# Count fills on two queues with weight fills inside the chain of count adds, a transposed first product in layer 1's mixture, and row transfers over all 128 partitions

**Trace summary.** How to read it: one execution, slowest core, us unless ns; L and a number is a source line. 1 busy time by engine, 2 the same in 40 slices (tenths; PEclk the granted TensorE clock), 3 DMA queues, 4 the chain that set the end, 5 groups by cost and what they waited for, 6 DMA issues and landing times. The chain is left out here.

```text
span 4683.3 us, 48572 instructions
## 1 busy us (share of the span) xinstructions
PE 3035.3 (65%) x14259; PEld 2225.4 (48%) x14260; DVE 2351.5 (50%) x5039; ACT 553.2 (12%) x1527; POOL 2470.7 (53%) x1832
## 2 busy tenths in 40 slices
PE   1225417510699998058812999996979488883893
PEld 1114205410699987035502888885534233332552
DVE  6999897820599987112226334314243254442004
ACT  0001111110000001011103010003320011111120
POOL 5457777777355555676673000067774277772003
PEclk9996667855899998579956999997989655555896
DMA  9942222241899988356642333330013333333222
GB/s 356 403 106 41 28 27 28 34 77 0 298 380 371 340 304 256 68 115 133 133 108 59 132 136 138 137 112 16 2 57 120 110 105 104 105 103 72 79 102 64
DMA packets 353153, 627.51 MB, mean 134 GB/s; under 512 B 176679, under 2 KB 272903, under 8 KB 327018
## 3 DMA queue, kind: packets, MB, share of 16 engines
q1 hardware_dynamic: 161633, 451.22, 27.4%
q0 software_dynamic: 174320, 121.67, 14.8%
q10 hardware_dynamic: 17040, 52.59, 2.8%
HBM read 479.01 MB, written 145.55 MB: 133 GB/s over the span
## 5 line engine op out<-in xcount | busy, mean ns | idle before, releaser
L795 POOL DMA_INDIRECT weight_cells<-added_weight,added_row x391 | 679.5, 1738 | 520.9 <-DMA weight_cells<-added_weight,added_row 274.1
L449 POOL DMA_INDIRECT count_cells<-cells_count,added_row x391 | 711.5, 1820 | 291.5 <-issue 185.1
L1387 PE MATMUL g_acc<-XN,g_blocks 125*125 125x128 f32 x5000 | 568.0, 275 | 252.5 <-DMA g_blocks<-count_cells 242.7
L1616 POOL DMA_INDIRECT slots_dram<-sort_rec,sort_row x392 | 390.4, 996 | 645.1 <-DVE sort_row L1605 514.6
L1387 PEld LDWEIGHTS g_acc<-XN,g_blocks 125*125 125x125 f32 x5000 | 559.9, 190 | 257.2 <-issue 242.9
L1703 PE MATMUL g_acc<-g_H,g_blocks 125*125 125x256 f32 x2500 | 550.0, 380 | 19.6 <-DMA g_blocks<-weight_cells 19.0
L853 PE MATMUL g3g_pp<-g3g_got,g3g_hot 128*125 128x256 f32 x832 | 456.5, 658 | 122.7 <-DMA g3g_got<-relations,g3g_idx 78.4
L840 POOL DMA_INDIRECT g3g_got<-relations,g3g_idx x416 | 394.4, 948 | 249.7 <-ACT g3g_idx L833 128.7
L1703 PEld LDWEIGHTS g_acc<-g_H,g_blocks 125*125 125x125 f32 x2500 | 470.5, 188 | 91.3 <-issue 19.4
L655 DVE SCALAR_TENSOR_TENSOR same_product<-same_window,cells_id,same_earlier 128x1024 bf16<-128x1024 f32 x392 | 488.9, 1278 | 7.4 <-DMA same_window<-ids_dram 5.3
L1458 DVE SCALAR_TENSOR_TENSOR g_product<-g_ids,cells_id,g_weights 128x1024 bf16<-128x1024 f32 x392 | 480.6, 1281 | 7.8
(11 more groups left out here) (590 smaller groups left out, 4254.7 us busy)
## 6 DMA issues: line engine op xcount, KB each, us to landing
g_blocks<-count_cells SPq DMA_DIRECT2D x100, 1562.5 KB, 10.6
g_blocks<-weight_cells SPq DMA_DIRECT2D x50, 1562.5 KB, 6.6
count_cells<-edges_stripe POOLq DMA_DIRECT2D x25, 1562.5 KB, 46.0
weight_cells<-edges_stripe ACTq DMA_DIRECT2D x25, 1562.5 KB, 44.7
same_window<-ids_dram SPq DMA_DIRECT2D x49, 512.0 KB, 3.7
g_ids<-ids_dram SPq DMA_DIRECT2D x49, 512.0 KB
g_weights<-weights_dram SPq DMA_DIRECT2D x49, 512.0 KB
relations<-g_ys SPq DMA_DIRECT2D x25, 1000.0 KB
```

Of the source, the lines that this page charges most:

```text
L449: pool.indirect_dma_start(out=rows, out_offset=bass.IndirectOffsetOnAxis(ap=g.cell_row[:, t:t + 1], axis=0), in_=g.cell_count[:, t:t + 1], ...
L795: pool.indirect_dma_start(out=rows, out_offset=bass.IndirectOffsetOnAxis(ap=g.cell_row[:, t:t + 1], axis=0), in_=g.cell_weight[:, t:t + 1] ...
L1387: last = nc.tensor.matmul(acc[0:P, i % ACCS, 0:128], blocks[0:P, i % BLOCKS, t * P:(t + 1) * P], rhs[p][:, t, :], start=(t == 0), stop=(t ...
L1616: pool.indirect_dma_start(out=g.slots_dram[:, :], out_offset=bass.IndirectOffsetOnAxis(ap=self.row[:, c:c + 1], axis=0), in_=self.rec[:, c ...
```

**Timings so far.**

- time, median of 3: 4659.56 us (4647.42 to 4669.77)
- the profiled execution: 4685.09 us, span 4683.3 us
- busy: PE, PEld, DVE, ACT, POOL: 65%, 48%, 50%, 12%, 53%

**Task.**

```python
# layer 1, graph part: four convolutions over the same edges, with self loops
def gcn_conv(x, src, dst, W, b, n):
    h = x @ W
    deg = zeros(n).at[dst].add(1.0); dinv = rsqrt(max(deg, 1e-12))
    return segment_sum(h[src] * (dinv[src] * dinv[dst])[:, None], dst, n) + b
# layer 1, feed-forward part: 16 experts, each row goes to its best two
p, e = top_k(softmax(x @ gate_w + gate_b), 2)
y = sum_k p_k * (relu(x @ w1[e_k] + b1[e_k]) @ w2[e_k] + b2[e_k])
x = x + layer_norm(x + y) * gamma + beta
# layer 2, graph part: two convolutions with edge weights
out = segment_sum((x @ W.T)[row] * (dis[row] * ew * dis[col])[:, None], col, n) + b
# layer 3, graph part: one matrix for each of 8 relations
out = segment_sum((x @ W[r].T)[src of edges of type r], dst, n), summed over r
# layer 3, feed-forward part: 8 experts with capacity, each row goes to its best one
```

**Change tried.**

- Filling: three count fills stay on GpSimd's queue, the other 22 go on ScalarE's, which before held the weight fills. The weight fills are issued by GpSimd inside the chain of count adds, two ahead of each window from the second on. All 50 row gathers follow the three fills directly.
- Layer 1's graph part: each load of a block of the count table becomes five loads of 625 columns (2500 bytes per row).
- Weight windows are placed 29, 14 and 6 instead of 27, 19 and 3.
- Layer 1's mixture: the first product is made transposed (w1 stationary, rows moving), so that the bias is one per partition and goes with relu on ScalarE; TensorE's transposes of the hidden rows and VectorE's bias add fall away. w1 is loaded per slot, four slots ahead, and no longer kept.
- Indirect row transfers cover 128 partitions instead of 125, the extra three going to or from spare rows. Row stores and loads of 125 partitions are split in strips of 112 and 13.
- Layer 3's table has the row order node, relation instead of relation, node, so that a partition's store is one stretch of 8 KB instead of eight of 1 KB.

```diff
+STRIPS = ((0, 112), (112, P))
...
+FILLS = 2
+
+
+def add_window(nc, g, pool, w, e):
     rows = g.count_cells.rearrange("r (c a) -> (r c) a", a=1)
     if w == 0:
-        pool.wait_ge(g.counts_filled, 16 * T)
+        pool.wait_ge(g.first_filled, 16 * FIRST_FILLS)
+        pool.wait_ge(g.counts_filled, 16 * (T - FIRST_FILLS))
     pool.wait_ge(g.cells_ready, w + 1)
     if w:
         pool.wait_ge(g.counts_added, 16 * WT * w)
+
+        for j in range(FILLS * (w - 1), min(FILLS * w, T)):
+            pool.dma_start(g.weight_cells[j * 128:(j + 1) * 128, :],
+                           e.stripe[:, e.middle - j * P:e.middle - j * P + N]).then_inc(g.weights_filled, 16)
     for t in range(w * WT, min((w + 1) * WT, EC + 1)):
         pool.indirect_dma_start(out=rows, out_offset=bass.IndirectOffsetOnAxis(ap=g.cell_row[:, t:t + 1], axis=0),
                                 in_=g.cell_count[:, t:t + 1], in_offset=None, compute_op=ALU.add
                                 ).then_inc(g.counts_added, 16)
-def add_windows(nc, g, first, last):
+def add_windows(nc, g, e):
     @g.block.gpsimd
     def _(pool):
-        for w in range(first, last):
-            add_window(nc, g, pool, w)
-        if last == NW:
-            pool.wait_ge(g.counts_added, 16 * (EC + 1))
-
-
-FIRST_FILLS, FIRST_ROWS = 3, 8
+        for w in range(NW):
+            add_window(nc, g, pool, w, e)
+        pool.wait_ge(g.counts_added, 16 * (EC + 1))
+
+
+FIRST_FILLS = 3
...
                 pool.wait_ge(loaded, 96)
                 pool.wait_ge(striped, 1)
                 for j in range(FIRST_FILLS):
-                    fill(j)
+                    pool.dma_start(g.count_cells[j * 128:(j + 1) * 128, :],
+                                   e.stripe[:, MIDDLE - j * P:MIDDLE - j * P + N]).then_inc(g.first_filled, 16)
                 pool.wait_ge(rows_known, 32)
-                for t in range(FIRST_ROWS):
-                    gather_rows(t)
-                pool.wait_ge(ids_stored, 32)
-                for j in range(FIRST_FILLS, T):
-                    fill(j)
-                for t in range(FIRST_ROWS, T):
-                    gather_rows(t)
+                for t in range(T):
+                    for rows, index in ((g.XN, i_dst), (XS, i_src)):
+                        pool.indirect_dma_start(out=rows[:, t, :], out_offset=None, in_=x_dram[:, :],
+                                                in_offset=bass.IndirectOffsetOnAxis(ap=index[:, t:t + 1], axis=0)
+                                                ).then_inc(e.gathered, 16)
...
                 act.wait_ge(e.striped, 1)
-
-                act.wait_ge(g.counts_filled, 16 * T)
-                for j in range(T):
-                    act.dma_start(g.weight_cells[j * 128:(j + 1) * 128, :],
-                                  e.stripe[:, e.middle - j * P:e.middle - j * P + N]).then_inc(g.weights_filled, 16)
+                for j in range(FIRST_FILLS, T):
+                    act.dma_start(g.count_cells[j * 128:(j + 1) * 128, :],
+                                  e.stripe[:, e.middle - j * P:e.middle - j * P + N]).then_inc(g.counts_filled, 16)
...
-EARLY_WINDOWS, MIDDLE_WINDOWS = 27, 46
-
-
-def expert_loads(nc, g, a, c):
-
-    NE, _, F = a["L1_ffn_w1"].shape
-    n = NE // EXPERT_LOADS
-
-    def load(w, name, width):
-        def start(sp):
-            sp.dma_start(w[:, :].rearrange("p (c k n) -> p c k n", c=EXPERT_LOADS, n=width)[:, c],
-                          a[name][c * n:(c + 1) * n].rearrange("e (k p) n -> p (e k) n", p=128)).then_inc(g.w_loaded, 16)
-        return start
-
-    return [load(g.w1, "L1_ffn_w1", F), load(g.w2, "L1_ffn_w2", D)]
+EARLY_WINDOWS, MIDDLE_WINDOWS = 29, 43
...
+PIECE = N // 5
...
-                sp.dma_start(blocks[:, i % BLOCKS, :], g.count_cells[j * 128:(j + 1) * 128, :]).then_inc(loaded[i % BLOCKS], 16)
+                for c in range(0, N, PIECE):
+                    sp.dma_start(blocks[:, i % BLOCKS, c:c + PIECE],
+                                 g.count_cells[j * 128:(j + 1) * 128, c:c + PIECE]).then_inc(loaded[i % BLOCKS], 16)
...
-            nc.vector.scalar_tensor_tensor(out=rec[:, :, 3], in0=rec[:, :, 3], scalar=float(N),
-                                           in1=rec[:, :, 0], op0=ALU.mult, op1=ALU.add)
+            nc.vector.scalar_tensor_tensor(out=rec[:, :, 3], in0=rec[:, :, 0], scalar=8.0,
+                                           in1=rec[:, :, 3], op0=ALU.mult, op1=ALU.add)
...
-        relations = g.relations.rearrange("(r p t) d -> t p r d", r=NR, p=P)
+        relations = g.relations.rearrange("(p t r) d -> t p (r d)", r=NR, p=P)
...
-                    sp.dma_start(relations[bass.ds(i * G + j, 1)].rearrange("a p r d -> p (a r) d"),
-                                 ys[0:P, j, :].rearrange("p (r d) -> p r d", d=D)).then_inc(stored[j], 16)
+                    for lo, hi in STRIPS:
+                        sp.dma_start(relations[bass.ds(i * G + j, 1), lo:hi].rearrange("a p n -> p (a n)"),
+                                     ys[lo:hi, j, :]).then_inc(stored[j], 16)
...
+            def spare_rows(dve):
+
+                nc.vector.tensor_scalar(spare[:, :], g.iota_p[:, :], float(2 * T), float(128 * SLOTS - 2 * T * P), ALU.mult, ALU.add)
+                dve.drain()
+                nc.vector.tensor_scalar(posf[:, :], g.iota[:, 0:2 * T], spare[:, :], None, ALU.add)
...
-                                                out_offset=bass.IndirectOffsetOnAxis(ap=posi[0:P, 2 * t + k:2 * t + k + 1], axis=0),
-                                                in_=g.XN[0:P, t, :], in_offset=None).then_inc(scattered, 16)
+                                                out_offset=bass.IndirectOffsetOnAxis(ap=posi[:, 2 * t + k:2 * t + k + 1], axis=0),
+                                                in_=g.XN[:, t, :], in_offset=None).then_inc(scattered, 16)
...
-            w1f, w2f = g.w1[:, :], g.w2[:, :]
-            b = sb1("b", [128, AHEAD, F + D])
+            w1 = sb1("w1", [128, AHEAD, K2, F])
+            w2f = g.w2[:, :]
+            b = sb1("b", [128, AHEAD, D])
...
+                def load_hidden(e, j):
+                    sp.dma_start(w1[:, j, :, :], a["L1_ffn_w1"][bass.ds(e, 1)].rearrange("a (k p) n -> p (a k) n", p=128)
+                                 ).then_inc(w1_loaded[j], 16)
...
+                        sp.wait_ge(h_made, n + 1)
+                        load_hidden(e[j], j)
+
                         sp.wait_ge(y_put, n + 3)
+                        sp.dma_start(results[bass.ds(n, 1)].rearrange("a p d -> (a p) d"), ys[:, j % 2, :]).then_inc(stored[j % 2], 16)
...
-                def hidden(n, expert, j):
+                def hidden(n, loads, j):
+                    pe.wait_ge(w1_loaded[j % AHEAD], loads * 16)
                     pe.wait_ge(x_read, n + 1)
-                    for k in range(K2):
-                        last = nc.tensor.matmul(pH[:, j % 2, :], xT[:, j % 2, k * 128:(k + 1) * 128],
-                                                w1f[:, bass.ds(expert * (K2 * F) + k * F, F)],
-                                                start=(k == 0), stop=(k == K2 - 1))
+                    for f in range(KF):
+                        for k in range(K2):
+                            last = nc.tensor.matmul(pH[:, j % 2, f * 128:(f + 1) * 128],
+                                                    w1[:, j % AHEAD, k, f * 128:(f + 1) * 128],
+                                                    xT[:, j % 2, k * 128:(k + 1) * 128],
+                                                    start=(k == 0), stop=(k == K2 - 1))
                     last.then_inc(h_made, 1)
...
-                        hidden(n + 1, expert[j + 1], j + 1)
-                        pe.wait_ge(h_put, n + 1)
-                        for k in range(KF):
-                            last = nc.tensor.transpose(pU[:, j % 2, k * 128:(k + 1) * 128], h[:, j % 2, k * 128:(k + 1) * 128], g.ident[:, :])
-                        last.then_inc(h_turned, 1)
+                        hidden(n + 1, i + (1 if j + 1 < AHEAD else 2), j + 1)
                         turn_rows(i + (1 if j + 2 < AHEAD else 2), (j + 2) % AHEAD)
...
-                        act.wait_ge(h_turned, n + 1)
-                        nc.scalar.activation(hT[:, j % 2, :], pU[:, j % 2, :], ACT.Relu).then_inc(h_read, 1)
+                        act.wait_ge(h_made, n + 1)
+                        for f in range(KF):
+                            last = nc.scalar.activation(hT[:, j % 2, f * 128:(f + 1) * 128], pH[:, j % 2, f * 128:(f + 1) * 128],
+                                                        ACT.Relu, bias=row(b1, expert[j], f, f + 1, p=128))
+                        last.then_inc(h_read, 1)
                         read_rows(n + 2, j)
...
-                def put_hidden(n, loads, j):
-                    dve.wait_ge(b_loaded[j], loads * 32)
-                    dve.wait_ge(h_made, n + 1)
```

(65 more changed lines are left out.)

61 lines of the change are left out of this document (30 added, 31 removed).

**Estimate beforehand.** Up to 1195 us GpSimd's chain of count adds was taken to set the time, and PE to bound layer 1's graph part. The terms summed to 190 us, hence 4470; 20 kept for misses gave 4490 us, range 4410 to 4590.

**Effect.** New time over old: 0.9558, so faster.

The changed kernel takes 4456.06 us, the median of four executions (4448.8 to 4458.81), against 4653.49 us before (4647.03 to 4669.77): a ratio of 0.9558, 95% interval 0.953 to 0.9586. The profiled execution of the changed kernel took 4455.88 us.

A forecast was written before the change was run, and what follows sets the result against it.

The forecast's parts named there:

- The fills: GpSimd's count adds before layer 1: first window starts near 150 us, chain ends at 1100 despite 55 us for weight fills; gain 40 us.
- The weight windows beside layer 1: Layer 1's graph part: loads of 2500 bytes per row cut windows from 30.7 to about 21 us; scatter 55 us earlier.
- The mixture: Layer 1's experts: they lose 38.4 us of transposes in PE's stream and some waits; gain 45 us.
- Row transfers around the experts: Layer 1's scatter and gather: a transfer takes 0.95 us over 128 partitions against 1.18 over 125; 12 us gained in each.
- Given back: Between the gather and layer 2: six weight windows instead of three stand there, giving back about 20 us of 124.
- Layer 3's table: Stores of 8.14 us each on SP pace it, against 7.3 us of PE per tile; gain with its tail 35 us.
- the first theory afterwards: Layer 3's table with the old row order, strips kept: stretches of 1 KB make the store slow; +35 to +40 us.
- Layer 3's own row transfers: Layer 3's own scatter and gather: gain 10 us.
- the allowance: Whole kernel: 20 us kept back for misses, making the forecast 4490 us instead of 4470.
- The slower outcome: Whole kernel: fills hold back adds (100 us), piece loads starve PE (100 us), w1 slows experts; about 4700 us, chance 0.04.

**Why the kernel became 4.4% faster, and where the prediction was right and wrong.**

The kernel went from 4653 to 4456 us, and the forecast was 4490 us with a range of 4410 to 4590. The main cause is that GpSimd's chains of small adds wait much less beside bulk transfers (59.65 us once in front of layer 1, 13 us a window during it, now 2 and 6), together with layer 1's experts, where TensorE no longer transposes the hidden rows and then waits for the relu: a slot takes 3.73 us instead of 4.88. Put back alone, the old form of the mixture costs 69 us, whole block loads 55 us, the old order of the fills 48 us, the unsplit transfers over 125 partitions 31 us, and the old row order of layer 3's table 2 us. These add up to 205 us, near the 197 that were gained, but they are not shares of it: the piece loads are worth 55 us with 29 weight windows in front of the scatter, two more than before, the new placement of the windows gives 28 us back, and the faster indirect row transfers were not put back alone. In the traces the scatter of layer 1's rows went from 76 to 62 us from first to last start, the gather of its results from 75 to 69.

- **The fills, forecast 40 us, 56 in the traces.** The mechanism was right: the second window of count adds had started only at 262 us, behind the weight fills, and now starts at 176.6. The forecast took 55 us for the 25 weight fills inside the chain. They cost about 20: windows with fills take 21.1 us each, and all 49 windows together 19.9 on average, against 19.5 with the fills outside. Of the 1.6 us more, 1.5 are the two issues themselves, so the bytes that they move held back the adds by next to nothing. With the fills put back the first block load of layer 1 came 46 us later; no run puts back the other 10 us of this stretch, which probably came with the row gathers over 128 partitions.
- **The weight windows beside layer 1, forecast from 30.7 us to 21 each, and 55 us for an earlier scatter; the scatter came 30 us earlier after layer 1's last block product.** The direction was right: windows took 27.4 and 28.8 us on average in two traces before and take 23.7 now, and the scatter now waits for VectorE and not for the windows. The 55 us were counted from 1950.6 us, the start of the scatter in an execution that lost 25 us just there; in one near the median it starts at 1924.7. With one load per block instead of five the scatter starts 54 us later (1893.5 against 1839.9 us, time +55 us), as 29 windows and not 27 stand in front of it. TensorE was not starved: 480.9 us busy in 500 with the pieces, 482.4 without.
- **The mixture, forecast 45 us, measured 77 us in the experts' stretch and 69 in time.** This is the term that was mis-sized most. The forecast counted the 38.4 us of busy transposes and "some waits", 7 us. A slot went from 4.88 to 3.73 us: 0.44 by the transposes' place in the stream, 0.70 in front of the second product (0.55 of it a wait for the chain of transpose and relu), 0.08 in the second product itself, less 0.07 in the first. The profile of the kernel before had shown that wait as 35.0 us of idle time in front of the second product, and 38.4 and 35.0 together come near the 77.
- **Row transfers around the experts, forecast 24 us.** From the scatter to the experts' first product 17.5 us were gained, 14 of them in the scatter; the gather gave 6 and not 12.
- **Given back, forecast 20 us, 28 measured, about 34 without the faster gather in the same stretch.** Six weight windows now stand between the gather and layer 2 instead of three, and TensorE waits 55.5 us for their last blocks instead of 19.0.
- **Layer 3's table, forecast 35 us, measured 40.** The forecast read the pace rightly from the 8.14 us that SP was held by each store: from first to last store 22 us were gained, and 18 in the tail behind it. It did not say what makes the store slow; the first theory afterwards, the stretches of 1 KB, was wrong: with the old row order put back and the strips kept, nothing changed (4458.0 us). The stores over 125 partitions moved at 120 to 134 GB/s with a DMA share of 0.31 to 0.35, in 1 KB or in 8 KB stretches, and at that rate 1000 KB take the 8 us. The Trainium skill, "DMA: Bandwidth & Descriptors", section "Why a DMA increments its semaphore by 16 and not by 1", says that the number of DMA engines is the largest up to 16 that divides both patterns' slowest dimension, which makes 5 for 125 partitions. The trace agrees: the store of 3125 KB ran at a share of 0.31 and 128 GB/s, and 5/16 is 0.3125. With the first transfers of the scatter beside it, the same store had a share of 0.47 and 162 GB/s unsplit, and 0.87 and 298 GB/s in strips of 112 and 13.
- **Layer 3's own row transfers, forecast 10 us, 9 measured** from the first gather to the end, of which 5 lie in the scatter and 2 in the last gather.
- **The total, and luck in it.** The terms summed to 190 us, and 20 were taken off for misses; the traces show 200, the medians 197. From layer 1's last block product to layer 2's first block load the forecast had 104 us and the traces have 96: 32 us too few for the mixture stand against 25 too many for the scatter and some 15 for the gather and what was given back. That this part came out so near is luck. The measured time lies 34 us below the forecast, 20 of them the allowance.
- **The slower outcome did not come.** The forecast named three things that would make the kernel slower: fills that hold back the adds by 8 us a window, piece loads that starve TensorE by 1 us a block, and w1's loads slowing the experts. Measured were: less than 2 us more for a window with fills than for one without, no loss for TensorE, and first products without a wait (0.0 us idle in their group), though 0.5 MB of w1 come in per slot.

That large loads in long rows hold back the adds is shown: at nearly the same bytes and the same TensorE time, loads of 312.5 KB in rows of 2500 bytes let 169 adds through in 500 us, and loads of 1562.5 KB in rows of 12.5 KB 147. Whether the length of the rows or the size of the transfer does it is open, as both changed together. The Trainium skill, "DMA: Bandwidth & Descriptors", section "Queues, rings and completion order", describes each DMA engine as taking turns between queues packet by packet; that would make an add wait longer behind longer packets. The measured order agrees, and so do the packet counts, 29260 of 8 KB or more with whole loads against 16463 with pieces, but no run here shows an add waiting behind a packet.

**What to carry to other kernels.**

Ask of each chain of small dependent transfers what else is in the DMA queues while it waits to land: bulk fills belong ahead of it or in small portions inside it, and bulk loads beside it should come in smaller pieces with shorter rows. When a matrix product's result is transposed and then waited for, count the wait that the transposition puts into the stream, not its busy time alone; producing the result transposed saved 77 us where the transposes had been busy for 38.4. Look at the DMA share of a transfer that is slow for its bytes: a share near 5/16 pointed at the 125 partitions, and two transfers, of 112 and 13, cured it.

**What was not expected of the hardware.**

- An indirect row transfer over 128 partitions is issued in 0.95 to 0.96 us, one over 125 in 1.18 to 1.20 us, though it moves fewer rows (medians of layer 1's scatter and gather).
- SP was held 8.14 us per store when the store was slow and in 1 KB stretches, 0.26 us when it was as slow but in 8 KB stretches, and 0.38 or 0.32 us in strips. In the second case the lateness only shows at the end, as 30 us in which nothing runs.
- Two executions of the same kernel differed by 25 us in how long GpSimd took for the weight windows around the gate of layer 1, at equal times up to there.
